# Softplus moved to GpSimd and fewer products with C on it, in a selective-scan kernel

## What was changed

The three softplus operations move from VectorE to GpSimd, where they follow the products of states 11, 12 and 13 of the tile before; L470 moves behind state 14. The first of them becomes a plain subtraction, since ScalarE now takes the 1 off again in one more operation. GpSimd makes four products with C in place of six, VectorE twelve in place of ten, and rows of C have two buffers in place of three.

```diff
-POOLED = (1, 2, 5, 9, 10, 12)
-POOL_AT = (6, 7, 9, 13, 14, 15)
-ROW_AT = (3, 4, 6, 10, 11, 13)
-TOTAL_AT = (6, 7, 11, 13, 14, 15)
-CSLOTS = 3
+POOLED = (1, 2, 9, 10)
+POOL_AT = (5, 7, 14, 15)
+ROW_AT = (2, 4, 10, 12)
+TOTAL_AT = (6, 11, 14, 15)
+CSLOTS = 2
...
+                def softplus_pool(part, t, group):
+
+                    mag, ex, total = dt[:, (t + 1) % TILES, :], u[:, (t + 1) % TILES, :], dt[:, t, :]
+                    if part == 0:
+                        pool.wait_ge(sp_act, group * 4 + 4)
+                        pool.tensor_tensor(mag, mag, ex, ALU.subtract).then_inc(sp_sum, 1)
+                    if part == 1:
+                        pool.tensor_tensor(total, u[:, t, :], total, ALU.add).then_inc(sp_sum, 1)
+                    if part == 2:
+                        pool.wait_ge(sp_sum, group * 2 + 2)
+                        pool.tensor_tensor(total, total, mag, ALU.subtract).then_inc(dt_ready, 1)
...
-                            if i == 13:
-                                if t < TILES - 1:
-                                    scaled(k, c, t + 1, g + 1)
-                                elif nxt:
-                                    scaled(*nxt, 0, g + 1)
-
+                            if t < TILES - 1 or nxt:
+                                if i in (11, 12, 13):
+                                    softplus_pool(i - 11, (t + 1) % TILES, g + 1)
+                                if i == 14:
+                                    scaled(*((k, c, t + 1) if t < TILES - 1 else (*nxt, 0)), g + 1)
...
-                        act.activation(mag, ex, ACT.Copy, bias=1.0).then_inc(sp_act, 1)
+                        act.activation(mag, ex, ACT.Copy, bias=1.0).then_inc(sp_one, 1)
                         act.activation(u[:, t, :], ex, ACT.Ln, bias=1.0).then_inc(sp_act, 1)
+                        act.wait_ge(sp_one, g + 1)
+                        act.activation(mag, mag, ACT.Copy, bias=-1.0).then_inc(sp_act, 1)
...
-                    if part == 0:
-                        dve.wait_ge(sp_act, g * 4 + 4)
-                        dve.scalar_tensor_tensor(mag, mag, -1.0, ex, ALU.add, ALU.subtract).then_inc(sp_dve, 1)
-                    if part == 1:
-                        dve.tensor_tensor(total, u[:, t, :], total, ALU.add).then_inc(sp_dve, 1)
-                    if part == 2:
-                        dve.wait_ge(sp_dve, g * 2 + 2)
-                        dve.tensor_tensor(total, total, mag, ALU.subtract).then_inc(dt_ready, 1)
```

More of the change, by code:

```diff
@@ L110, in build @@
         yscan = sb("yscan", [128, TILES, L])
-        ARENA = 25578
+        ARENA = 24010
         arena = sb("arena", [128, ARENA])
@@ L230, in build @@
         sp_act = sem("sp_act")
-        sp_dve = sem("sp_dve")
+        sp_one = sem("sp_one")
+        sp_sum = sem("sp_sum")
         dt_ready = sem("dt_ready")
@@ L499, in step_body @@
                                 times_c(g, t, POOL_AT.index(i))
-                            if i == 13:
-                                if t < TILES - 1:
-                                    scaled(k, c, t + 1, g + 1)
-                                elif nxt:
-                                    scaled(*nxt, 0, g + 1)
+                            if t < TILES - 1 or nxt:
[3 more added lines that the diff above has]
+                                    scaled(*((k, c, t + 1) if t < TILES - 1 else (*nxt, 0)), g + 1)
+                for part in range(3):
+                    softplus_pool(part, 0, p * STEPS * TILES)
                 scaled(0, 0, 0, p * STEPS * TILES)
@@ L856, in _ @@
                 end_phase(dve, p, 0)
-                def softplus_dve(part, t, step):
-                    g = step * TILES + t
-                    mag, ex, total = dt[:, (t + 1) % TILES, :], u[:, (t + 1) % TILES, :], dt[:, t, :]
-                    if part == 0:
-                        dve.wait_ge(sp_act, g * 4 + 4)
-                        dve.scalar_tensor_tensor(mag, mag, -1.0, ex, ALU.add, ALU.subtract).then_inc(sp_dve, 1)
-                    if part == 1:
-                        dve.tensor_tensor(total, u[:, t, :], total, ALU.add).then_inc(sp_dve, 1)
-                    if part == 2:
-                        dve.wait_ge(sp_dve, g * 2 + 2)
-                        dve.tensor_tensor(total, total, mag, ALU.subtract).then_inc(dt_ready, 1)
                 def split_dve_part(part, step):
@@ L931, in step_body @@
                                 add_y(k, c, t - 1, g - 1)
[L932 to L936, removed]
                             if nxt and t == 2 and i in (4, 9):
@@ L939, in step_body @@
                     add_y(k, c, TILES - 1, g)
-                for part in range(3):
-                    softplus_dve(part, 0, p * STEPS)
                 for part in range(2):
```

## The program it belongs to

```python
dts = jax.nn.softplus(dts + dt_proj_b[None, :, :, None])
A = -jnp.exp(A_logs).reshape(K_, D_, N_)

def step(h, inp):
    xt, dtt, Bt, Ct = inp
    h = h * jnp.exp(dtt[..., None] * A) + (dtt * xt)[..., None] * Bt[:, :, None, :]
    return (h, jnp.einsum('bkdn,bkn->bkd', h, Ct))
```

## Where the time went without the edit

| | before |
|---|---|
| time, median of 3 | 12230.61 us |
| profiled execution, its own time | 12192.77 us |
| its span | 12190.2 us |
| VectorE busy | 10237.8 us (84%) |
| GpSimd busy | 8495.9 us (70%) |
| TensorE matmul busy | 8108.3 us (67%) |
| ScalarE busy | 4763.6 us (39%) |
| window 4000 to 5000 us: VectorE / GpSimd / TensorE busy | 948.30 / 865.27 / 683.72 us |
| same window: L868, L470 | 1395 ns and 1998 ns each |
| same window: DMA | 181 GB/s |
| whole span: L866, L868, L871, 192 of each | 982.1, 272.0, 368.6 us |

### One profiled run, no edit

The page is one execution under the profiler, slowest core; times in us unless marked ns, Lnnn a source line. Parts: engine busy times, 40 slices in busy tenths (PEclk is TensorE's granted clock), DMA queues, the critical chain, the costliest instruction groups (busy, mean ns, idle before and its releaser), DMA issues.

```text
span 12190.2 us, 132656 instructions
## 1 busy us (share of the span) xinstructions
PE 8108.3 (67%) x24892; PEld 4304.7 (35%) x24892; DVE 10237.8 (84%) x8118; ACT 4763.6 (39%) x8142; POOL 8495.9 (70%) x4596
## 2 busy tenths in 40 slices
PE   5676666666666666766666766666666666666666
PEld 2333333334333333333433333333343333333334
DVE  6999999964799999996479999999547999999964
ACT  2443444342344444444234444444323434444342
POOL 3888888851388898883138988888314888888831
PEclk8888888887788888888678888888867888888886
DMA  3665656540266565663036656656303556666530
GB/s 95 183 187 171 190 179 180 172 122 4 78 186 188 180 187 178 185 181 99 6 94 186 189 177 186 179 181 179 90 8 103 178 175 177 185 188 186 171 86 8
DMA packets 758965, 1791.37 MB, mean 147 GB/s; under 512 B 196999, under 2 KB 212680, under 8 KB 757652
## 3 DMA queue, kind: packets, MB, share of 16 engines
q1 hardware_dynamic: 711412, 1748.32, 48.0%
q10 hardware_dynamic: 47104, 38.55, 1.1%
HBM read 1744.74 MB, written 41.75 MB: 147 GB/s over the span
## 4 chain that ended last, share of the span: by engine, by line
issue 35%; POOL 22%; DVE 17%; PE 15%; DMA 6%; ACT 2%; SPq 2%; POOLq 1%; DVEq 1%; ACTq 0%
POOL arena L478 15%; DVE arena L884 8%; DMA arena<-bc_scratch 5%; POOL arena L487 4%; PE ps L1295 3%; PE ps L1199 3%; DVE arena L895 2%; PE ps L1324 2%; DVE xconv L855 2%; SPq L389 1%; POOL arena L470 1%; PE ps L1172 1%; PE ps L1287 1%; POOL arena L456 1%; PE ps L1191 1%
## 5 line engine op out<-in xcount | busy, mean ns | idle before, releaser
L884 DVE TENSOR_TENSOR_SCAN arena<-ps,carry,arena 128x784 f32<-128x784 f32 x3072 | 5558.9, 1834 | 370.7 <-POOL arena L478 310.2
L478 POOL TENSOR_TENSOR arena<-arena 128x784 f32<-128x784 f32 x3072 | 5772.7, 1907 | 125.6 <-DMA arena<-bc_scratch 115.9
L1199 PE MATMUL ps<-arena,ident 128*128 128x392 f32 x12288 | 5088.9, 558 | 0.0
L620 ACT ACTIVATE ps<-arena,negA 128x784 f32<-128x784 f32 x3072 | 2817.5, 917 | 5323.8 <-DVE arena L884 5023.4
L1199 PEld LDWEIGHTS ps<-arena,ident 128*128 128x128 f32 x12288 | 2656.9, 219 | 1704.7 <-issue 671.5
L1191 PE MATMUL ps<-arena,sel 96*128 (+1 forms) x3840 | 1117.6, 377 | 2944.7 <-DVE arena L895 2644.0
L487 POOL TENSOR_TENSOR arena<-arena 128x784 f32<-128x784 f32 x1152 | 2222.8, 1930 | 1043.9 <-DVE arena L884 580.6
L895 DVE TENSOR_TENSOR arena<-arena,ps 128x784 f32<-128x784 f32 x1920 | 1810.7, 943 | 170.8 <-PE ps L1191 169.3
L1191 PEld LDWEIGHTS ps<-arena,sel 96*128 96x128 bf16 x3840 | 301.5, 103 | 4016.7 <-DVE arena L895 3281.9
L456 POOL TENSOR_TENSOR arena<-arena,neg_half 112x4 f32<-112x4 f32 (+1 forms) x176 | 204.7, 1178 | 1875.0 <-DVE arena L1005 1692.3
L866 DVE SCALAR_TENSOR_TENSOR arena<-arena 128x784 f32<-128x784 f32 x192 | 982.1, 5115 | 64.5 <-ACT arena L576 64.5
(11 more groups left out here) (140 smaller groups left out, 6013.9 us busy)
## 6 DMA issues: line engine op xcount, KB each, us to landing
arena<-bc_scratch SPq DMA_DIRECT2D x2816, 392.0 KB
arena<-bc_scratch SPq DMA_DIRECT2D x2816, 196.0 KB
bc_scratch<-arena ACTq DMA_DIRECT2D x64, 196.0 KB, 3.6
xconv<-in_x SPq DMA_DIRECT2D x8, 1176.0 KB, 13.2
xn_scratch<-arena SPq DMA_DIRECT2D x4, 2352.0 KB, 10.6
c_scratch<-arena ACTq DMA_DIRECT2D x64, 147.0 KB, 4.4
arena<-c_scratch ACTq DMA_DIRECT2D x64, 147.0 KB, 2.2
arena<-xn_scratch SPq DMA_DIRECT2D x4, 2352.0 KB, 13.3
```

The lines of the kernel that those rows point to most:

```text
L478: pool.tensor_tensor(hb[:, (t * N + i) % HSLOTS, :], u[:, t, :], b_sb[:, j, :], ALU.mult).then_inc(dbx_ready, 1)
L620: act.activation(dA[i % 2], dt[:, t, :], ACT.Exp, scale=negA[:, k * UPS + t * N + i:k * UPS + t * N + i + 1]).then_inc(dA_ready, 1)
L884: dve.tensor_tensor_scan(here, dA[i % 2], here, carry[:, t * N + i:t * N + i + 1], ALU.mult, ALU.add).then_inc(h_ready, 1)
L1199: mm = pe.matmul(ps[:, y_bank + h, 0:RCH], ident[:], buf[:, h * RCH:(h + 1) * RCH], start=False, stop=False, skip_group_check=True)
```

## A guess before measuring

VectorE bounds the kernel before at 49.5 us a tile, GpSimd after at 45.7 us (44.4 us of operations, 1.3 us of waits); 192 tiles x 3.8 us gain 730 us, giving 11,500 us, range 11,270 to 11,800 us.

## Timing with the edit

The edit saved 8.1% of the run time.

The changed kernel takes 11,237.69 us, median of 8 runs (11,226.52 to 11,256.05); the kernel before takes 12,237.85 us beside it, median of 8 (12,184.11 to 12,271.10). The ratio is 0.9186, 95% interval [0.9169, 0.9203]. The predicted time was 11,500 us with a range from 11,270 us: the direction held, the gain was 1,000 us instead of 730.

A forecast was written before the change was run, and what follows sets the result against it.

The forecast's parts named there:

- VectorE set the pace: Scan stage before the change: a tile takes 49.5 us, and VectorE is busy 948 us of the 1,000 us window.
- softplus cost it far more than its work: Three softplus operations on VectorE: 5.57, 1.94 and 1.40 us, taken for waiting on GpSimd; moving them frees 8.9 us per tile.
- VectorE's need of about 40 us a tile: VectorE per tile: 46.9 us, less 8.9 us of softplus, plus 1.9 us for two products with C.
- the limit moves to GpSimd: After the change GpSimd, not VectorE, bounds the tile: it loses two products (3.9 us) and gains three operations of 1.85 us.
- Its idle share before: GpSimd before the change: idle 12% of the time, mostly having run ahead and waiting for a scan or a release.
- 44.4 + 6 us: Slower case on GpSimd: 6 us of waits per tile make 50.5 us a tile and a kernel of 12,420 us.
- The price of a tile on GpSimd, 45.7 us: GpSimd per tile after the change: about 44.4 us of operations plus 1.3 us of waits.
- GpSimd's operations were taken at 44.4 us: GpSimd's products, L470 and three softplus operations per tile: 45.4 us summed, about 44.4 us where neighbouring records overlap.
- The waits were put at 1.3 us: GpSimd's waits per tile for rows of B and hand-overs, added to its operations: 1.3 us.
- The feared stalls at the end of a tile: GpSimd stalls where softplus, two products and L470 bunch, with two C slots: 6 us per tile; chance of slower 0.04.
- one long wait end with a run of GpSimd products: First softplus operation on VectorE: one took 9.89 us, ending about when a run of GpSimd products ended; elsewhere 1.09 us.

## Review

### Why the prediction had the direction right and the size wrong

The main cause of the measured gain: before, VectorE made three softplus operations per tile that read two SBUF tensors, and these excluded GpSimd's products, which ran beside them in runs without a gap. The first of the three was often passed over by every product that GpSimd had ready, until GpSimd came to a product with C whose scan stood on VectorE behind the waiting operation, and stopped; 81 of 192 took over 5 us for 0.96 us of work. With one added wait that lets this operation in, and no other change, the kernel before went from 12,230.9 to 11,669.3 us: 562 of the 1,000 us. The other 430 us (11,669 to 11,238) are put down to what is left of softplus on VectorE, 6.0 us a tile with its ordinary waits, in exchange for two products of 0.945 us and a GpSimd that became the limit; this part is a remainder, and no run splits it.

- That VectorE set the pace and that softplus cost it far more than its work, because of GpSimd: right. With three spare operations of this kind put back beside the changed kernel it took 13,065 us; with the same three reading one input from PSUM, 11,500 us.
- VectorE's need of about 40 us a tile after the change: right, 910.9 us in 22.5 tiles, 40.5 us.
- That the limit moves to GpSimd: right, it is busy 983 of 1,000 us. (Its idle share before was 13.5%, 134.7 of 1,000 us, and not 12%, and 44.4 + 6 us make 50.4 us a tile and not 50.5 us; nothing hangs on either.)
- The price of a tile on GpSimd, 45.7 us: wrong, and this is the step that failed. It measured 44.4 us, and 1.3 us x 192 tiles = 250 us is nearly the whole miss of 262 us. Two terms were too large. GpSimd's operations were taken at 44.4 us from rows in which VectorE's softplus had itself held them up; without it they take 983 / 22.5 = 43.7 us (a product 1,859 ns instead of 1,902). That the exclusion works both ways was visible before the change, in a product of 2.60 us. The waits were put at 1.3 us and measured 17.1 / 22.5 = 0.8 us. The low end of the range, 11,270 us, allowed 230 us, 1.2 us a tile, which is just the two together (0.7 + 0.5 us); the time lay another 32 us below it.
- The feared stalls at the end of a tile, from four operations bunched there and only two C slots: absent. The products with C waited 5.0 us in 1,000.
- The prediction saw one long wait end with a run of GpSimd products. Not seen were how many such waits there were, that the wait stopped GpSimd too, and that the kernel before has two levels, 12,162 to 12,277 us in 17 of 21 runs and 11,735 to 11,801 us in four. Against the lower level, with a median of 11,761 us, the change would have brought some 4.4% (11,238 / 11,761 = 0.956), so the size of the gain also rests on the level that the kernel before happened to be at.

The two halves of the change need each other. With softplus moved and six products kept, GpSimd was so full that a small VectorE subtraction of two SBUF tensors, 0.35 us before, took 9.07 us on average, and three of four runs came to 12,435 to 12,464 us, the fourth to 11,893 us; at neither level was that faster than the kernel before. With four products and softplus left where it was the kernel took 12,032 us. Only both together gave 11,238 us, in all 8 runs within 30 us; there that small subtraction took over 5 us in 4 of 128 cases, 61 us together. Why it is passed over so seldom there, with GpSimd 98% busy, isn't settled.

The Trainium skill, SBUF — State Buffer, section "Who interferes with whom", says that issue order and not the shape of the operation decides who blocks. The traces agree as far as the shape goes: turning the three-operand operation into a plain subtraction left both levels where they were (ratio 1.0003 at the lower one). What decides at the end of a GpSimd operation whether VectorE gets in or is passed over stays open; in the trace before, an operation that came 0.79 us after the start of a product took 1.88 us and one that came 0.73 us after it took 9.21 us. The moment is not what tells these two apart, but the product that was running is: the first came during a product with B, the second during one with C. Of the 56 that came during a product with C 55 took over 3 us, and of the 132 that came during one with B 32 did. That is no fixed rule either: with the first operation turned into a plain subtraction, in a run at the lower level, it was 17 of 55 and 7 of 133, and with the added wait none of the 53 that came during a product with C took over 3 us.

### What to carry to other kernels

Where VectorE and GpSimd run side by side, list the VectorE operations that read two SBUF tensors and look at the smallest, the median and the largest duration of each, not at the mean: 0.96, 2.2 and 10.5 us for one line meant here that it was passed over. Three remedies are measured above: one wait that opens a gap in GpSimd's work, an input from PSUM (with spare operations), and the move to GpSimd together with two products fewer there. Then look at what ends the run of GpSimd operations: here it was the first one that needed a result from behind the waiting operation. When such an operation moves, look which other one of its kind is left, and price the engine that takes the work from rows that the old contention did not lengthen.

### What the runs showed of the hardware that was not expected

- An operation of 0.35 us on VectorE took 17.04 us while nine GpSimd operations that started after it passed it over back to back, none of them lengthened; another of 0.95 us took 15.05 us beside eight. The end of the run, not the end of one operation, let it in.
- The same kernel came out at two levels 470 us apart, and the passing over is large enough to make them: an added wait that touched nothing of TensorE gave one level in four runs, 11,654 to 11,677 us, just under the lower of the two, while the kernel before was at the upper one in all six runs beside it.
- The mean granted clock of TensorE changed with the waits: 0.834 in the trace before, 0.852 with the added wait, 0.858 after the change, 0.816 with the spare operations of two SBUF inputs and 0.871 with those of one. In the trace before it was 0.85 from 4,207 to 4,217 us, where VectorE waited and TensorE was busy 3.14 of 10 us, and 0.55, near the lower of its levels (1.2 of 2.4 GHz), in the 8 us behind, where TensorE had work again. The edits between these runs that moved it, the added wait and the place of one input, touched nothing of TensorE, so the waits changed the clock. TensorE is not the limit (762 us busy of 1,000 after the change); that the clock gave nothing back to the time is argued from that and not shown.
